# The order of the norm's operations in a tridiagonalisation step, and constant products in TensorE's waits of a four-layer graph network kernel

**Trace summary.** One profiled execution on the slowest core, in us unless ns is written; L12 is line 12 of the kernel. 1 busy time (PEld: TensorE's weight loads), 2 busy tenths in 40 slices (PEclk: granted clock), 3 DMA queues, 4 the chain that ended last, 5 costly groups with the idle time before them and its releaser, 6 DMA issues. The chain is left out here.

```text
span 2966.2 us, 47735 instructions
## 1 busy us (share of the span) xinstructions
PE 1923.0 (65%) x12128; PEld 1692.4 (57%) x12128; DVE 2081.9 (70%) x12407; ACT 825.9 (28%) x3204; POOL 255.3 (9%) x367
## 2 busy tenths in 40 slices
PE   6888888888888888100000030785977878878777
PEld 6777777777777777100000030564756757767666
DVE  6777777777777777999989999675445355354453
ACT  1222222222222222200000010452544434434434
POOL 0000000000000000323222310121000010010010
PEclk9999999999999999555555565897989889889888
DMA  0000000000000000100000000110000000000000
GB/s 25 1 1 1 1 1 1 1 1 1 1 1 1 1 1 1 47 0 0 1 1 1 0 1 0 36 60 25 4 10 14 0 14 14 0 14 14 0 7 7
DMA packets 23025, 22.98 MB, mean 8 GB/s; under 512 B 1584, under 2 KB 19664, under 8 KB 22736
## 3 DMA queue, kind: packets, MB, share of 16 engines
q1 hardware_dynamic: 20304, 13.15, 1.5%
q0 software_dynamic: 2560, 8.39, 0.9%
HBM read 13.15 MB, written 8.39 MB: 7 GB/s over the span
## 5 line engine op out<-in xcount | busy, mean ns | idle before, releaser
L273 PE MATMUL bank<-const 128*128 128x128 f32 x3936 | 539.2, 280 | 0.0
L273 PEld LDWEIGHTS bank<-const 128*128 128x128 f32 x3936 | 495.7, 197 | 0.2
L698 DVE SCALAR_TENSOR_TENSOR q<-rec,nb,q 128x14 f32<-128x14 f32 (+1 forms) x1270 | 276.2, 256 | 0.0
L1430 ACT ACTIVATE gate<-bank,gbias 128x128 f32<-128x128 f32 (+3 forms) x576 | 209.1, 432 | 177.7 <-PE bank L1385 136.8
L694 DVE RECIPROCAL rec<-q 128x14 f32<-128x14 f32 (+1 forms) x1270 | 248.3, 237 | 12.4 <-DVE q L698 1.4
L805 PE MATMUL bank<-tq,const 128*128 128x1 f32 x2 | 0.6, 362 | 367.6 <-DVEq L885 367.6
L805 PEld LDWEIGHTS bank<-tq,const 128*128 128x128 f32 x2 | 0.5, 310 | 367.7 <-DVEq L885 367.7
L348 ACT ACTIVATE nrm<-nx,tiny 128x1 f32<-128x1 f32 x256 | 75.4, 294 | 471.6 <-DVE nx L410 471.6
L295 PE MATMUL bank<-xx,const 128*128 128x128 f32 x512 | 122.2, 322 | 113.5 <-DVE xx L471 109.7
L313 PE MATMUL bank<-R,A 128*128 128x128 f32 x1280 | 192.3, 282 | 2.9 <-DVE A L479 2.9
L1375 PE MATMUL bank<-hcur,WihT 128*128 128x128 f32 (+2 forms) x768 | 184.9, 404 | 0.0
(11 more groups left out here) (367 smaller groups left out, 4567.1 us busy)
## 6 DMA issues: line engine op xcount, KB each, us to landing
xnext<-in_x SPq DMA_DIRECT2D x16, 256.0 KB, 3.6
x_scratch<-x1out POOLq DMA_DIRECT2D x16, 256.0 KB, 3.6
xin<-x_scratch SPq DMA_DIRECT2D x16, 256.0 KB, 2.8
out<-yout POOLq DMA_DIRECT2D x16, 256.0 KB, 2.8
const<-in_consts SPq DMA_DIRECT2D x1, 1495.5 KB, 6.2
adjN<-in_adj SPq DMA_DIRECT2D x1, 256.0 KB, 6.7
wqkv<-in_L_gnn_Wqkv SPq DMA_DIRECT2D x1, 192.0 KB, 7.3
W<-in_L_gnn_W SPq DMA_DIRECT2D x2, 64.0 KB, 3.3
```

The source lines that it names most:

```text
L273: mm(banks[7][:, 0, 0:P], ones, ident1, start=True, stop=True)
L698: done[side] = ch.mark(v.scalar_tensor_tensor(q[:, r, 0:points], rec[:, side, 0:points], nb2[:, max(r, r + side):max(r, r + side) + 1], q[ ...
L1430: A_(gate[g][k][:, 0:width_], fl(banks[4 * g + k])[:, 0:width_], ACT.Tanh if k == G_ else ACT.Sigmoid, bias=gbias[:, (p - 1) * GATES + k:( ...
```

**Old kernel.**

- median of 3 runs: 2964.99 us (2964.76 to 2967.92)
- the profiled execution, its own time: 2967.82 us
- its span, first to last instruction: 2966.2 us
- PE, DVE, ACT, POOL busy: 1923.0, 2081.9, 825.9, 255.3 us
- mean granted TensorE clock over the span: 0.836

**Reference program.**

```python
x = _layernorm(x + _L0_gnn_ref(x, adj, ...))   # causal attention, adj added to the scores
x = _layernorm(x + _L1_gnn_ref(x, adj, ...))   # spectral: U from eigh(L_norm)
x = _layernorm(x + _L2_gnn_ref(x, adj, ...))   # attention with scores * graph
x = _layernorm(x + _L3_gnn_ref(x, adj, ...))   # two graph products, then LSTMs

# L1
_, U = jnp.linalg.eigh(L_norm)                 # 256 x 256
agg = jnp.einsum('mn,bnd->bmd', U.T, features)
out = relu(agg @ W1 + b1) @ W2 + b2
return jnp.einsum('nm,bmd->bnd', U, out)
# L3, after the two graph products
for p in range(1, 5):                          # an LSTM over windows of p nodes
    wins = h[:, :nw * p, :].reshape(Bv * nw, p, Hd)
    last = _lstm_last(Wih[p - 1], Whh[p - 1], ..., wins)
    h = h.at[:, idx, :].set(...)               # idx: the last node of each window
```

**Change tried.** In the tridiagonalisation, the operations on the norm (`sgn`, `n2s`, `inv`, `nrms`) are placed ahead of those on the correction: `sgn` and `n2s` ahead of `Ec`, and `inv` and `nrms` ahead of `Cc`. No operation is added or removed. In the loop of L1 to L3, TensorE gets a `keep_warm(bank, calls)`, whose call is a product of `ones` with a constant table of 256 columns into a bank of the group that is free there. In one pass there are 6 + 1 calls before the transposes of `x2` (groups 0 and 1), 4 + 4 before those of `ex`, 9 + 1 before those of `x3`, and 2 + 2 before the products of each of n = 1, 3 and 6. For n = 3 and 6 a wait on the third gate of the step before comes first, because its bank is written. Line numbers behind the new lines move.

```diff
--- before.py
+++ after.py
@@ -408,21 +408,20 @@
 
                             dve.wait_ge(h_s, k + 1)
                             v.tensor_reduce(nx[:, :], pS[:, own].rearrange(by_sum, c=2), AX.X, ALU.add).then_inc(h_n2, 1)
+                            dve.wait_ge(h_n2, k + 1)
+                            i_sgn = ch.mark(v.tensor_scalar(sgn[:, :], x0, 0.0, 0.5, ALU.is_ge, ALU.subtract))
+                            ch.reach(i_sgn)
+                            i_n2s = ch.mark(v.tensor_tensor(n2s[:, :], n2, sgn[:, :], ALU.mult))
                             if j:
                                 i_E = correction()
-                            dve.wait_ge(h_n2, k + 1)
-                            i_sgn = ch.mark(v.tensor_scalar(sgn[:, :], x0, 0.0, 0.5, ALU.is_ge, ALU.subtract))
+                            dve.wait_ge(h_nrm, k + 1)
+                            i_inv = ch.mark(v.reciprocal(inv[:, :], nrm[:, :]))
+                            i_nrms = ch.mark(v.tensor_tensor(nrms[:, :], nrm[:, :], sgn[:, :], ALU.mult))
                             if j:
                                 ch.reach(i_E)
                                 i_C = ch.mark(v.tensor_reduce(Cc[:, here, :], Ec[:, here, :, 0:w], AX.X, ALU.add))
-                            ch.reach(i_sgn)
-                            i_n2s = ch.mark(v.tensor_tensor(n2s[:, :], n2, sgn[:, :], ALU.mult))
-                            dve.wait_ge(h_nrm, k + 1)
-                            i_inv = ch.mark(v.reciprocal(inv[:, :], nrm[:, :]))
-                            i_nrms = ch.mark(v.tensor_tensor(nrms[:, :], nrm[:, :], sgn[:, :], ALU.mult))
                             ch.reach(i_nrms)
                             i_tau = ch.mark(scaled(tau, n2s[:, :], inv[:, :], nrms[:, :]))
-
                             dve.wait_ge(h_z, k + 1)
                             if j:
                                 ch.reach(i_C)
@@ -1283,6 +1282,9 @@
                     def after(name, g, per=1, k=0):
                         pe.wait_ge(S[name], it * G * per + g * per + k + 1)
 
+                    def keep_warm(bank, calls):
+                        for _ in range(calls):
+                            mm(bank[:, 0, :], ones, ident[:, 0, :], start=True, stop=True)
 
                     for g in range(G):
                         pe.wait_ge(x1_loaded[g], it * 16 + 16)
@@ -1308,6 +1310,7 @@
                         last.then_inc(S["u1"], 1)
 
                     for g in range(G):
+                        keep_warm(banks[4 * g], 6 if g == 0 else 1)
                         after("x2", g)
                         for r in range(ROWT):
                             last = nc.tensor.transpose(flat(banks[4 * g])[:, r, :], zt[g][:, r, :], ident1)
@@ -1328,6 +1331,8 @@
                         last.then_inc(S["hn"], 1)
                     for g in range(G):
                         for b in range(PB):
+                            if b == 0:
+                                keep_warm(banks[4 * g + 1], 4)
                             after("ex", g, PB, b)
                             if b == 1:
                                 after("hnc", g)
@@ -1346,6 +1351,7 @@
                         last.then_inc(S["y2"], 1)
 
                     for g in range(G):
+                        keep_warm(banks[4 * g], 9 if g == 0 else 1)
                         after("x3", g)
                         for r in range(ROWT):
                             last = nc.tensor.transpose(flat(banks[4 * g])[:, r, :], x1out[g][:, r, :], ident1)
@@ -1377,6 +1383,10 @@
                             if n == 0:
                                 after("hc", g)
                             else:
+                                if j == 0:
+                                    if n > 1:
+                                        pe.wait_ge(S["gact"], gate_count(it, n - 1, g, 2))
+                                    keep_warm(banks[4 * g + F_], 2)
                                 pe.wait_ge(S["hnew"], it * G * NL + (n - 1) * G + g + 1)
                             for k in gates_of(j):
                                 dst = slots(banks[4 * g + k][:, :, :].rearrange("p t j -> p (t j)"), p)
```

**Effect.** The kernel now needs 0.92% less time.

The changed kernel takes 2939.23 us (median of 4 runs, 2936.85 to 2940.17), the kernel before 2966.12 us in the same comparison (4 runs, 2964.76 to 2967.92). The ratio is 0.9908, with a 95% interval of 0.9891 to 0.9925. The forecast was 2929 us in a range of 2918 to 2952: the side and the range are right, and the time came 10 us above the forecast. The profiled span is 2937.5 us, where it was 2966.2, at a mean granted clock of 0.870, where it was 0.836.

A forecast was written before the change was run, and what follows sets the result against it. TensorE, partly at its lower clock, was taken to bound L1 to L3, and VectorE's dense chain to zr the tridiagonalisation. Gains of 8.6 and 27 us, 36 together, gave 2929 us, range 2918 to 2952.

The forecast's parts named there:

- Part two, the calls: L1 to L3: constant products in TensorE's waits hold the clock; 3.4 us gained a pass, 27 in eight passes.
- `x2`: Transposes of x2 to L1324: six calls hidden in 3.63 us of wait; 0.95 us gained a pass.
- `x3`: L1351 to L1364: nine calls hidden in 5.46 us of wait; 2.0 us gained a pass, bounds 1.0 and 2.7.
- `ex`: Products with the softmax, L1344: 3.8 us instead of 4.93, taken at an even chance as 0.55 us a pass.
- LSTM: Steps n = 1, 3 and 6: 0.8 us gained, 0.1 lost and 0.8 lost; 0.1 lost a pass in sum.
- The even chance I gave `ex`: L1344's 1.1 us gain counted as 0.55, since some 1.9 us of idle between transposes stay without a call.
- Part one, the order: Tridiagonalisation, norm ahead of correction: 6.6 us from late steps and 2.0 from early ones, 8.6 together, bounds 2 and 12.
- so `tau` comes at 0.78 to 0.85: Late steps: with the new order tau follows nx by 0.78 to 0.85 us, more for wide corrections.
- `zr` starts everything that comes later in the step: Tridiagonalisation: the start of zr, 0.98 us after nx in the late step shown, was taken as what counts.
- the sign named for part one: Late step as wide as the one shown: zr about 0.92 us after nx would show the order's gain.
- the last five: Last five of 16 steps in early blocks: 0.05 us gained each over eight blocks, 2.0 us.
- VectorE's order is worth nothing: Rival, chance 0.08: every operation costs its place wherever it stands, so the reordering gives 0 and the calls' gain stays: 2938.
- The clock holds only where little idle is left: Rival, chance 0.20: x2 gains 0.95, LSTM loses 0.1, ex and x3 see the clock fall as before: 2949.

The follow-up runs named there:

- the last kernel: Changed kernel with new order only in early steps, LSTM calls only before group 0, four more calls before group 1's second softmax transposes: 2916.41 us, ratio 0.9827.
- the other kernel: Changed kernel without the two calls ahead of group 1's products at LSTM steps n = 1, 3 and 6: 2919.42 us, ratio 0.984.

**Why the prediction was right, and where it was not.**

**Part two, the calls.** Forecast 27 us, measured 26.9 in the profiled executions and 0.991 alone. Term by term, forecast and measured per pass: `x2` 0.95 and 0.89; `x3` 2.0 and 1.98; `ex` 0.55 and 1.09; LSTM -0.1 and -0.34. The even chance I gave `ex` came out on the good side in seven passes of eight. The first pass and the second, each a microsecond short, brought the sum back to 27. So the mechanism was right, and that its sum came within 0.3 us is luck: `ex` gave more, and the LSTM and two passes gave less. The signs in the LSTM were as forecast (gain at n = 1, loss at n = 6), and so was the reason: the calls before group 1 don't fit any wait. What I didn't work out is that n = 1 does not need them either.

**Part one, the order.** Forecast 8.6 us, measured about none, and this is the step that failed: "so `tau` comes at 0.78 to 0.85". It comes at 0.88 to 0.93. I had read 0.10 for an operation that waits for nothing, and put it in front of `Ec`. But `Ec` waits for three semaphores, two of them by way of a register operation that stands in the very rows of the change that I quoted, and moving it behind `n2s` put these waits on the path. The kernel with the waits ahead of `nx` has `tau` at 0.81 to 0.86, near the forecast, and shows their price, 0.07 to 0.09. That price is not the whole of the miss. With the waits out of the way, `tau` comes at 0.81, 0.83 and 0.86 in the 3rd, 7th and 15th step of a late block, and before the change it came at 0.81, 0.85 and 0.91. That is a gain of nothing to 0.05, where I had counted 0.055 in every step. The rows show what I left out: `nx`, `sgn` and `n2s` now start 0.19 behind each other (928.81, 929.00, 929.19), as each needs the one before. In the old order `Ec` and `Cc` stood between them and started in that time. The sentence "`zr` starts everything that comes later in the step" failed too. In a late step it is `tau`, 0.25 ahead of `u`, so the sign named for part one, `zr` about 0.92 behind `nx`, looked at the wrong operation, and it read 1.05. In the early wide ones, where both were in play, this mistake worked the other way: the step shown gained 0.12 us (4.41 to 4.29), where I had counted 0.08, and the five places from the 11th to the 15th gained 3.2 to 3.4 us over the eight early blocks, where I had 2.0 for the last five.

**The rivals.** By its time, "VectorE's order is worth nothing" (2938) was nearest. Its mechanism wasn't what happened: the order is worth a gain in one half (3.2 to 3.4 us in the early 11th to 15th steps) and a loss in the other (3.7 to 4.1 in the late 3rd to 15th). Nor did an operation cost the same wherever it stood: `n2s`, which needs `sgn`, starts 0.19 behind it, but `inv`, which doesn't need `Ec`, starts at 929.46, while `Ec` runs from 929.36 to 929.54. "The clock holds only where little idle is left" did not come: 1.57 us of idle at `x3` left the clock at 1.00 in all passes of the changed kernel, and 1.85 at `ex` in all but one. Something like it came in single passes, and in seven of eight at L1349 once `x2` or `x3` had no calls.

The remaining difference, 2939 against 2929, is the 8.6 us of part one and about one more, by which the kernel before was slower in the comparison (2966.1) than in the forecast (2965.0).

**What to carry to other kernels.**

Before you move an operation up in a dense chain, look at everything that it waits for: a wait whose semaphore was set long ago is not free, and two of them cost 0.07 to 0.09 us here. Look also at what filled the time between an operation and the next one that needs its result: put back to back, the second only waits, here until 0.19 us after the start of the first. Then ask which of two inputs of the next operation is the late one; shortening the way to the other gives nothing, as when `zr` came 0.05 earlier here and the step was no shorter. And constant products that hold the clock were worth their place here in TensorE's waits, of 1.66 to 5.46 us before the change, at `x2`, `ex` and `x3`; between two groups that run back to back they cost their full length, 0.86 us each time, and gave nothing back.

**What the runs showed of the hardware.**

- Two waits on VectorE whose semaphores had been raised before cost 0.07 us ahead of `Ec` and 0.09 ahead of `nx`, and `zr` came 0.05 earlier in the 15th step when one of its two waits went to another operation.
- In a chain of small operations on VectorE, one that needed the result of the one before started 0.19 us behind it (`nx`, `sgn`, `n2s`), and one that didn't, and had no extra wait, started 0.07 to 0.10 behind it (`inv` behind `Ec`, `nrms` behind `inv`).
- The length of an idle time did not decide alone whether the granted clock fell. In the same place and kernel, with the same 1.85 us before it, L1349 took 3.84 us in some passes and 5.46 in others. 1.58 us at `x3` preceded a fall in three passes of the last kernel (a granted clock of 0.57 from 2394 to 2398 us) and not in the other five, and 2.02 us at n = 1 preceded a slow stretch (4.42 us, a clock of 0.61) in five passes of the kernel without LSTM calls and not in three (2.82 us, 1.00). The passes in which the clock fell varied in one execution and between kernels with the same code in these layers: the products with the softmax took 4.92 us in the second pass with the change and 4.95 in the fifth with the calls alone, and 3.84 in the other passes of both.
- Falls moved without an edit near them: with the tridiagonalisation 6.7 us shorter and the loop's code the same, six passes of eight had the slow L1349 (5.05 to 5.47 us) instead of two (5.46). All five executions had a lower mean clock (0.866 to 0.868) than three of the other kernel's four (0.869 to 0.870). That the shorter work is the cause isn't shown.
